# First loads, setup work and the order of the gathered adds in a two-layer audio tower

## The edit

Identity and token weights get a semaphore of their own and are loaded right behind the first input; TensorE's first wait is for these alone. The transposes of the bias rows and of Wq stand behind the first product, ScalarE's copies of the rows before the first embedding. VectorE's first setup part stands behind the first statistics, GpSimd's scaling of the keys behind the first norm. The gathers are issued choice by choice (k outside, piece s inside), each choice has its own semaphore, and the adds wait choice by choice. The diff, without an empty table `FILL` and the loop over it that emits nothing:

```diff
@@ -374,6 +378,7 @@
 
         x_in, const_in, wts_in, exp_in, peer_in = (sem("x_in"), sem("const_in"), sem("wts_in"), sem("exp_in"),
                                                    sem("peer_in"))
+        first_in = sem("first_in")
         setup_v, setup_p, setup_pe, setup_a, v_set = (sem("setup_v"), sem("setup_p"), sem("setup_pe"),
                                                       sem("setup_a"), sem("v_set"))
         out_done, xs_zero = [sem(f"out_done{i}") for i in range(4)], sem("xs_zero")
@@ -381,7 +386,7 @@
 
         xs_out, w_in = sem("xs_out"), [sem(f"w_in{i}") for i in range(RING)]
         x_ld, ys_out, g_in = ([sem(f"x_ld{i}") for i in range(2)], [sem(f"ys_out{i}") for i in range(2)],
-                              sem("g_in"))
+                              [sem(f"g_in{i}") for i in range(TOPK)])
         rt_mask, rt_count, rt_tiles, rt_rank, rt_slots, rt_pick, rt_rows = (
             sem("rt_mask"), sem("rt_count"), sem("rt_tiles"), sem("rt_rank"), sem("rt_slots"), sem("rt_pick"),
             sem("rt_rows"))
@@ -474,7 +479,8 @@
                 sp.dma_start(dst, src).then_inc(wts_in, 16)
 
             load_x(0)
-            const(ident[:, :], a["c_ident"])
+            sp.dma_start(ident[:, :], a["c_ident"]).then_inc(first_in, 16)
+            sp.dma_start(act_raw[:, 0:4, :], a["L0_tok_W"].rearrange("d (j k) -> d j k", k=128)).then_inc(first_in, 16)
             for name, src in (("tok_b", "L0_tok_b"), ("tb", "L0_attn_tb"), ("cb", "L0_attn_cb"),
                               ("aw", "L0_attn_aW"), ("frb", "L0_attn_frb"), ("ffb", "L0_attn_ffb"),
                               ("bq", "L1_attn_bq"), ("bk", "L1_attn_bk"), ("bv", "L1_attn_bv")):
@@ -487,7 +493,6 @@
                           a[src].rearrange("(o d) -> o d", o=1))
             const(rows[0:SH * FC, :], a["L1_ffn_se_b1"].rearrange("e (c f) -> (e c) f", f=128))
             const(ab[:, :], a["L0_attn_ab"].rearrange("(o d) -> o d", o=1))
-            const(act_raw[:, 0:4, :], a["L0_tok_W"].rearrange("d (j k) -> d j k", k=128))
             const(act_raw[:, 4:8, :], a["L0_ffn_Wq"].rearrange("(j r) d -> r j d", r=128))
             wts(tw[:, :, :], a["L0_attn_tW"].rearrange("i d n -> d i n"))
             wts(cw[:, :, :], a["L0_attn_cW"].rearrange("i d n -> d i n"))
@@ -552,7 +557,8 @@
                 _, bl, _, n = BATCHES[b]
                 t = XB * (x - RB_BASE[bl])
                 if t == 0 and bl >= 2:
-                    sp.wait_ge(g_in, 16 * XDMAS * (BLOCKS[bl - 2][-1] + 1))
+                    for landed in g_in:
+                        sp.wait_ge(landed, 16 * NSUB * (BLOCKS[bl - 2][-1] + 1))
                 sp.wait_ge(dn_out, b + 1)
                 sp.dma_start(ys_dram[bl % 2][TS * t:TS * (t + n), :].rearrange("(t p) d -> p t d", p=TS),
                              ybuf[:, x % 2, 0:n, :]).then_inc(ys_out[x % 2], 16)
@@ -578,16 +584,20 @@
                 n = src.shape[0]
                 return pe.transpose(o, src, ident[0:n, 0:n])
 
-            pe.wait_ge(const_in, N_CONST[0])
-            tr(B0[:, 0:NROWS], rows[:, :]).then_inc(setup_pe, 1)
+            pe.wait_ge(first_in, 32)
             for j in range(4):
                 ins = tr(B1[:, 128 * j:128 * j + 128], act_raw[:, j, :])
             ins.then_inc(setup_pe, 1)
-            for j in range(4):
-                ins = tr(B2[:, 128 * j:128 * j + 128], act_raw[:, 4 + j, :])
-            ins.then_inc(setup_pe, 1)
-
-            pe.wait_ge(setup_a, 2)
+
+            pe.wait_ge(setup_a, 1)
+
+            def setup_rows():
+
+                pe.wait_ge(const_in, N_CONST[0])
+                tr(B0[:, 0:NROWS], rows[:, :]).then_inc(setup_pe, 1)
+                for j in range(4):
+                    ins = tr(B2[:, 128 * j:128 * j + 128], act_raw[:, 4 + j, :])
+                ins.then_inc(setup_pe, 1)
 
             def setup_rest():
 
@@ -943,6 +953,8 @@
                         patch_pieces(g, i)
                 if (g := at("product")) is not None:
                     patch_product(g)
+                    if g == 0:
+                        setup_rows()
                 for i in range(2):
                     if (g := at(f"ln_in_a{i}")) is not None:
                         ln_in(A, g, i)
@@ -1042,13 +1057,14 @@
             pool.memset(t8[:, :, :], -1.0).then_inc(setup_p, 1)
 
             pool.wait_ge(setup_p, 1)
-            pool.wait_ge(setup_v, 1)
-            pool.tensor_tensor(kn[:, :], kn[:, :], nhalf[0:PK, 0:2], ALU.pow).then_inc(setup_p, 1)
-            pool.wait_ge(setup_p, 2)
-            for i in range(2):
-                ins = pool.tensor_tensor(keys2[:, 2 * i:2 * i + 2, :], keys[:, 2 * i:2 * i + 2, :],
-                                         spread(kn, PK, 2, HALF), ALU.mult)
-            ins.then_inc(setup_p, 1)
+            def setup_keys():
+                pool.wait_ge(setup_v, 1)
+                pool.tensor_tensor(kn[:, :], kn[:, :], nhalf[0:PK, 0:2], ALU.pow).then_inc(setup_p, 1)
+                pool.wait_ge(setup_p, 2)
+                for i in range(2):
+                    ins = pool.tensor_tensor(keys2[:, 2 * i:2 * i + 2, :], keys[:, 2 * i:2 * i + 2, :],
+                                             spread(kn, PK, 2, HALF), ALU.mult)
+                ins.then_inc(setup_p, 1)
 
             links = [0]
 
@@ -1130,7 +1146,7 @@
 
             def fetch(g, i):
 
-                (s, k), bl = divmod(i, TOPK), BLOCK_OF[g]
+                (k, s), bl = divmod(i, NSUB), BLOCK_OF[g]
                 n = SUBS[s][1]
                 if i == 0:
                     for r in range(2):
@@ -1138,7 +1154,7 @@
                     after(pool, out_sum, NSUB * g)
                 u = NSUB * BLOCKS[bl].index(g) + s
                 pool.indirect_dma_start(gbuf[0:n, s, k, :], None, ys_dram[bl % 2],
-                                        bass.IndirectOffsetOnAxis(slot[0:n, bl % 2, u, k:k + 1], 0)).then_inc(g_in, 16)
+                                        bass.IndirectOffsetOnAxis(slot[0:n, bl % 2, u, k:k + 1], 0)).then_inc(g_in[k], 16)
 
             def scatter(bl, g, i):
 
@@ -1173,6 +1189,8 @@
                 for i in range(2):
                     if (g := at(f"ln_a{i}")) is not None:
                         ln(A, g, i)
+                        if g == 0 and i == 0:
+                            setup_keys()
                     if (g := at(f"ln_b{i}")) is not None:
                         ln(B, g, i)
                 if (g := at("probs_a")) is not None:
@@ -1201,12 +1219,14 @@
         @block.scalar
         def _(ae):
             ae.wait_ge(setup_pe, 1)
-            ae.copy(cols[:, :], B0[:, 0:NROWS])
-            ae.mul(identW[:, :], ident[:, :], WSCALE)
-            ae.mul(hcols[:, :], B0[:, 0:NROWS], 0.5).then_inc(setup_a, 1)
-            ae.wait_ge(setup_pe, 2)
             ae.copy(wtokT[:, :, :].rearrange("p j d -> p (j d)"), B1[:, :]).then_inc(setup_a, 1)
-            ae.wait_ge(setup_a, 2)
+
+            def setup_cols():
+                ae.wait_ge(setup_pe, 2)
+                ae.copy(cols[:, :], B0[:, 0:NROWS])
+                ae.mul(hcols[:, :], B0[:, 0:NROWS], 0.5)
+                ae.mul(identW[:, :], ident[:, :], WSCALE).then_inc(setup_a, 1)
+                ae.wait_ge(setup_a, 2)
 
             def setup_rest():
                 ae.wait_ge(setup_pe, 4)
@@ -1422,6 +1442,8 @@
                     if (g := at(f"pieces{i}")) is not None:
                         pieces(g, i)
                 if (g := at("embedded")) is not None:
+                    if g == 0:
+                        setup_cols()
                     embedded(g)
                 for i in range(2):
                     if (g := at(f"norm_a{i}")) is not None:
@@ -1510,20 +1532,21 @@
                 dve.wait_ge(v_set, chain[0])
 
             dve.wait_ge(setup_p, 1)
-            dve.wait_ge(wts_in, N_WTS[0])
-            set_link(dve.tensor_tensor(sq[0:PK, 0:2 * HALF], keys[:, 0:2, :].rearrange("p c k -> p (c k)"),
-                                       keys[:, 0:2, :].rearrange("p c k -> p (c k)"), ALU.mult))
-            set_link(dve.tensor_reduce(kn[:, :], sq[0:PK, 0:2 * HALF].rearrange("p (c k) -> p c k", k=HALF), AX, ALU.add))
-            dve.tensor_scalar(kn[:, :], kn[:, :], 1e-24, None, ALU.max).then_inc(setup_v, 1)
-
-            dve.wait_ge(setup_pe, 3)
-            set_link(dve.tensor_copy(wqcT[:, :], B2[:, :]))
-            for t in (wqcT, bqc):
-                set_link(dve.tensor_reduce(bqm[:, :], heads(t, 128), AX, ALU.add))
-                set_link(dve.tensor_scalar(bqm[:, :], bqm[:, :], 1.0 / QD, None, ALU.mult))
-                set_link(dve.tensor_tensor(heads(t, 128), heads(t, 128), spread(bqm, 128, H, QD), ALU.subtract))
-            dve.sem_inc(setup_v, 1)
-            dve.tensor_scalar(merge16[:, :, :], merge[:, :, :], 1.0 / WSCALE, None, ALU.mult)
+            def setup_first():
+                dve.wait_ge(wts_in, N_WTS[0])
+                set_link(dve.tensor_tensor(sq[0:PK, 0:2 * HALF], keys[:, 0:2, :].rearrange("p c k -> p (c k)"),
```

(24 more changed lines are left out.)

## The program it belongs to

```python
h = tok(x)                                   # 92 patches of 16x32 values -> 128, W: 128x512
h = h + L0_attn(layernorm(h))                # gated layers (tW, cW), scores, softmax, gates ffW, frW
h = h + L0_ffn(layernorm(h))                 # product-key experts: Wq, keys0, keys1, top 16 of 4096
h = h + L1_attn(layernorm(h))
x = layernorm(h)
gate_probs = softmax(x @ gate_w.T)
top_v, top_i = top_k(gate_probs, 4); top_v = softmax(top_v)
routed = sum over e of combine[:, e] * mlp_e(x)     # 16 experts, 4 chosen per token
shared = (mlp_0(x) + mlp_1(x)) / 2
h = h + routed + shared                      # 32 sequences x 92 tokens x 128
```

## Where the time went without the edit

| | |
|---|---|
| time, median of 3 runs | 1353.42 us (1350.69 to 1354.23) |
| the profiled execution | 1348.17 us, its span 1346.3 us |
| PE busy | 1101.7 us (82%) |
| DVE busy | 924.7 us (69%) |
| ACT busy | 657.1 us (49%) |
| POOL busy | 737.2 us (55%) |
| mean granted clock of TensorE | 0.855 |
| chain that ended last | DVE 35%, PE 29%, POOL 19%, issue 7%, ACT 6%, DMA 3% |

### Its profile

The page is one execution under the profiler, slowest core; times in us unless marked ns, Lnnn a source line. Parts: engine busy times, 40 slices in busy tenths (PEclk is TensorE's granted clock), DMA queues, the critical chain, the costliest instruction groups (busy, mean ns, idle before and its releaser), DMA issues.

```text
span 1346.3 us, 24865 instructions
## 1 busy us (share of the span) xinstructions
PE 1101.7 (82%) x7523; PEld 864.1 (64%) x7523; DVE 924.7 (69%) x5871; ACT 657.1 (49%) x1656; POOL 737.2 (55%) x927
## 2 busy tenths in 40 slices
PE   3567678787788898899887988898978998997992
PEld 2334454565456777677666766777766787986882
DVE  1139986997798778977898599858993699613011
ACT  1233214442534467456644466656544674674561
POOL 1026134511567367146778773347787887666753
PEclk8566559685968898989898989998988999997996
DMA  4600000000002334143314543144146564765792
GB/s 104 184 0 10 3 1 1 12 1 1 1 11 83 110 105 137 41 126 109 92 58 120 152 126 96 57 138 114 57 133 186 162 192 154 239 207 152 246 301 75
DMA packets 96654, 137.91 MB, mean 102 GB/s; under 512 B 9285, under 2 KB 71176, under 8 KB 96520
## 3 DMA queue, kind: packets, MB, share of 16 engines
q0 software_dynamic: 30336, 100.85, 24.3%
q1 hardware_dynamic: 66184, 35.47, 9.4%
HBM read 112.76 MB, written 23.53 MB: 101 GB/s over the span
## 4 chain that ended last, share of the span: by engine, by line
DVE 35%; PE 29%; POOL 19%; issue 7%; ACT 6%; DMA 3%; SPq 0%; POOLq 0%; DVEq 0%; ACTq 0%
PE bank L575 26%; POOL gbuf L1140 5%; DVE idx L1625 4%; POOL wbuf L1164 3%; PE bank L579 3%; POOL xs_dram L1154 3%; DVE idx L1607 3%; DVE sc L1613 3%; DVE hot L1675 3%; DVE cand L1637 2%; DVE top L1619 2%; DVE hot L1682 1%; DMA wbuf<-in_c_experts_dram,wrow 1%; DVE best L1634 1%; DVE cand L1646 1%
## 5 line engine op out<-in xcount | busy, mean ns | idle before, releaser
L1401 ACT ACTIVATE hid<-bank,wbuf 128x128 f32<-128x128 f32 x672 | 192.8, 380 | 73.2 <-PE bank L575 72.8
L575 PE MATMUL bank<-xTs,wbuf 128*128 128x128 f32 x1344 | 197.3, 294 | 8.6 <-DMA wbuf<-in_c_experts_dram,wrow 8.0
L1164 POOL DMA_INDIRECT wbuf<-in_c_experts_dram,wrow x168 | 170.8, 1017 | 59.8 <-issue 33.8
L575 PE MATMUL bank<-wbuf,hid 128*128 128x128 f32 x1344 | 188.6, 286 | 6.7 <-ACT ybuf L1413 5.1
L575 PEld LDWEIGHTS bank<-xTs,wbuf 128*128 128x128 f32 x1344 | 179.0, 206 | 23.0 <-issue 13.9
L575 PEld LDWEIGHTS bank<-wbuf,hid 128*128 128x128 f32 x1344 | 173.0, 201 | 12.9 <-ACT hid L1401 6.3
L1154 POOL DMA_INDIRECT xs_dram<-xtok,slot x96 | 101.7, 1059 | 35.6 <-issue 27.1
L1140 POOL DMA_INDIRECT gbuf<-ys_dram,slot x96 | 94.1, 980 | 46.7 <-issue 39.2
L1804 DVE SCALAR_TENSOR_TENSOR otile<-gbuf,wk,otile 128x128 f32<-128x128 f32 (+1 forms) x96 | 33.2, 400 | 102.6 <-DMA gbuf<-ys_dram,slot 101.8
L1547 DVE BATCH_NORM_STATS2 bn<-bank 128x6 f32<-128x128 f32 (+1 forms) x96 | 22.2, 286 | 103.7 <-PE bank L579 103.3
L1129 POOL TENSOR_TENSOR cw_<-cw_,zr 128x432 f32<-128x432 f32 (+1 forms) x24 | 24.8, 1034 | 97.9 <-DVE zr L1657 97.7
(11 more groups left out here) (266 smaller groups left out, 2679.0 us busy)
## 6 DMA issues: line engine op xcount, KB each, us to landing
xbuf<-xs_dram SPq DMA_DIRECT2D x39, 256.0 KB, 4.6
ys_dram<-ybuf SPq DMA_DIRECT2D x39, 256.0 KB, 2.8
xs_dram<-gbuf SPq DMA_DIRECT2D x2, 2432.0 KB, 16.2
xin<-in_x_dram SPq DMA_DIRECT2D x8, 372.0 KB
wbuf<-in_c_experts_dram,wrow POOLq DMA_INDIRECT x168, 5.1
xs_dram<-xtok,slot POOLq DMA_INDIRECT x96
gbuf<-ys_dram,slot POOLq DMA_INDIRECT x96
w<-in_L_ffn_se_w_dram SPq DMA_DIRECT2D x2, 512.0 KB
```

Of the source, the lines that this page charges most:

```text
L575: return pe.matmul(o, lhsT, rhs, start=start, stop=stop)
L1164: pool.indirect_dma_start(wbuf[:, r % RING, :], None, a["c_experts"], bass.IndirectOffsetOnAxis(wrow[:, bl % 2, t:t + 1], 0)).then_inc(w_i ...
L1401: ins = ae.activation(hid[:, k % 3, f, :], UP[k % 2][:, 128 * f:128 * f + 128], ACT.Gelu, bias=bias)
```

## Measured

Change in run time: -0.83%.

| | before | after |
|---|---|---|
| time, median | 1352.92 us (1346.17 to 1354.53, 8 runs) | 1340.47 us (1338.72 to 1342.17, 8 runs) |
| ratio to before | 1 | 0.9917, 95% interval 0.9898 to 0.9935 |
| profiled execution, its span | 1348.17 us, 1346.3 us | 1341.99 us, 1340.2 us |
| PE, DVE, ACT, POOL busy, us | 1101.7, 924.7, 657.1, 737.2 | 1097.4, 924.4, 657.1, 741.1 |
| mean granted clock of TensorE | 0.855 | 0.860 |

The kernel is faster by 11.2 us by the ratio (0.0083 x 1352.92; interval 8.8 to 13.8). The two profiled spans differ by only 6.1 us: the runs of before spread over 8.4 us, and its profiled run is a quick one while that of after is its third slowest of eight. So the traces are used for where time is won or lost, and the timed runs for how much.

A forecast was written before the change was run, and what follows sets the result against it. One dependence chain was taken to set the pace at both ends, a mesh of four engines in the middle. Start 4.8 plus adds 2.7 and 2.7 gave 10.2 us off 1353.4: predicted 1343 us, range 1338 to 1349.5.

The forecast's parts named there:

- 2.7 us at each: Gathers: nine of twelve adds run while later gathers land, minus 2.7 us at the end and again at 1205.22.
- The start: Kernel start: token weights issued at about 2.7 instead of 7.25 us, TensorE 5.2 us earlier; net 4.6 to 5 us.
- The copies moved behind the first product: Between first product and embedding: row transpose and ScalarE copies add 0.9 us; four transposes instead of nine ahead save 0.3.
- The work moved off the path: VectorE's setup behind the first statistics: ends near 23.5 us, before its next group 0 work near 28.5, so costs nothing.
- the start's lead: From start to kernel end: most of the start's gain arrives, as no engine waits for an absolute time after setup loads.
- The sign of being wrong: Earlier start changes granted clock or queue interleaving; TensorE's chain share grows by over 2.5%: 1356 us; slower had chance 0.04.
- The sum: Whole kernel: 4.8 + 2.7 + 2.7 = 10.2 us, 0.75%, from 1353.4 to about 1343 us.

The follow-up runs named there:

- the repeat: The kernel after the change, unaltered, timed once more beside the kernel before on the same chip: 1340.79 us, ratio 0.9933 (0.9911 to 0.9954).

## Review

### Why the prediction came out right in sum and wrong at the start

**The main cause.** The gain comes mostly from VectorE adding the gathered rows of choices 0 to 2 while GpSimd still issues and the DMA engines still land the later ones. With the gathers changed alone the kernel took 1344.19 us against 1350.70 (ratio 0.9957, interval 0.9937 to 0.9977), 5.8 us. With the whole change but all waits ahead of the first add it took 1347.70 (0.9968), 4.7 to 6.9 us more than with the waits choice by choice (0.9933 and 0.9917), so neither the new order nor the four semaphores do it by themselves. The gain sits at two places. At the end, last gather to end of the span is 6.0 us where it was 8.5. Near 1205 us, where the next group's gathers wait for the same buffer, last gather to next gather is 6.7 us (7.35 with the gathers alone) where it was 9.8. With the waits put together again these are 8.9 and 9.85 us. The forecast had said 2.7 us at each, by nine adds of 0.3 us that leave the chain: right in mechanism, and in size to within a microsecond. The path between the places was not quite rigid. Over the traces (three with the old waits, five with the new) the time from the last gather before 1205 us to the point near 1237 where VectorE waits for all gathers fell from 37.8 to 33.9 us in the mean, 3.9 us; from there to the kernel's last gather it rose from 100.4 to 101.8; from there to the end it fell from 8.7 to 6.0. That nets 5.2 us. What took back the 1.4 us isn't shown.

**The start.** The forecast took 4.8 us off, by letting the token weights, issued at 2.95 instead of 7.25 us, take the 4.96 us that another load had taken behind them. This step failed: the token weights took 8.23 us, TensorE started at 11.23 instead of 12.66 us, and the embedding was stored 0.15 us earlier (0.9, 1.2 and 1.8 us in three other runs with this order of loads). With the start changed alone the kernel took 1349.06 us against 1350.70, ratio 0.9982 (0.9964 to 1.0001): between nothing and 4.9 us. The step was read off a load issued at 7.65 us, 6.9 us behind the input, when most of the input had moved (by the rates of the trace some 0.41 of the 0.46 MB issued first had moved by 8 us, an estimate). The token weights now queue right behind the 372 KB input of 93 rows. With the input issued third, they landed 2.8 us behind their issue, and the input 10.78 us behind its own, so that TensorE stood idle for it until 12.57; where the input is issued first, the traces don't show its landing. While the input was under way with next to nothing beside it, the DMA share was 0.20, about 3 of 16 engines. With the input cut into rows 0 to 79 and 80 to 92 the share was 0.89, the token weights took 3.53 us behind it, TensorE started at 5.68 us and the embedding was stored at 15.60 us. So neither of the two orders tried brought the 5 us, and the input cut in two did, with nothing else changed: what the forecast missed is how slowly this one load moves and that it holds up those behind it.

**The copies moved behind the first product (token weights by input).** The forecast charged them 0.9 us and gave 0.3 us for fewer transposes ahead. In the run after, TensorE's start to the product's start took 4.67 us for 4.96, which is the 0.3, and from the product's end to the embedding 0.76 us for 0.04, so the charge was 0.7. What took the rest of the 1.43 us was the product itself, 5.28 us for 4.43 in the same eight instructions; in the other traces with the new start they took 4.13, 4.53, 5.09, 5.12 and 5.17 us, and with the old one 4.77. That looks like a spread of runs, but as four of six are above 5 us with the new start and neither of two with the old, a price of the change isn't excluded. The forecast held this product constant.

**The work moved off the path.** That VectorE's and GpSimd's setup costs nothing behind the first norm held: the statistics still follow the transposes at once, and the setup is done before the first gated layer needs it. It also gave nothing here, as VectorE had been free within 0.04 us of need. But with the input cut in two the statistics began at 16.88 us, and VectorE's setup work in its old place ran until 23.25, so there it would have held up a faster start; no run tried that.

**Would the start's lead reach the end?** The forecast assumed that most of it would. The experiment that really started 5.6 us earlier ended 2.9 us earlier than the unaltered kernel (ratios 0.9905 and 0.9933, overlapping intervals). In the pair of traces the lead was whole at 320 us and gone by 757. The traces of four kernels with this start and the uncut input give the same picture, but the two-piece load has only one trace. The intervals hold a lead that arrives whole and one that is lost, so the assumption remains open.

**The sign of being wrong.** The forecast feared that TensorE's share of the chain would grow by over 2.5% and bring 1356 us. It read 33% in one trace after the change and 30% in another, for 29% before, and the kernel was faster in both comparisons; the mean granted clock was 0.860 and 0.858 for 0.855. A share of the chain that moves by 3 points between executions of one kernel is no such sign.

**The sum.** Forecast 10.2 us; measured 11.2 us (8.8 to 13.8), in the repeat 9.1 (6.2 to 12.0). The parts alone add up to 8.2 us. The total was met with some luck: the start's term of 4.8 us was twice the 2.4 us that the start gave alone, by a step that failed, and the width of the intervals covers what is missing. Whether the two parts give a few us more together than alone is open.

### What to carry to other kernels

Where an engine consumes what a sequence of loads brings, give each stage of the sequence its own semaphore and order the loads so that a stage is usable as a whole: here it takes nine of twelve adds off the chain, wherever the last landing or the reuse of the buffer bounds. Before a load is moved forward, look at what is ahead of it in the same queue, and at the DMA share while that runs: here a share near 0.2 with one large load under way was the sign that its shape, not its place, was to be changed. Whether a lead at the start of a long interleaved schedule reaches its end is to be timed, not assumed: here 5.6 us at the start were 2.9 us at the end, within the noise.

### What the runs showed of the hardware

The input's load of 93 rows and 372 KB moved at 62 to 65 GB/s at a DMA share of 0.20 to 0.21, and cut into 80 and 13 rows the same bytes with the loads beside them moved at 226 GB/s and a share of 0.89. The load holds up those behind it on its queue: the token weights, with 128 rows, took 8.23 us behind it (7.4, 7.7 and 8.4 in three other runs), 3.53 us behind the two pieces and 2.8 us ahead of it, from issue to landing, which fits with some of their engines being those that the input keeps busy, although no row here lists the engines one by one.

The same TensorE work at the same place took different times from run to run: the eight instructions of the first product from 4.13 to 5.28 us in eight traces, and one pair of matmuls of 512 columns near 72 us 2.07 us in the run before and 1.12 us in the run after. For the pair the granted clock shows it: 0.50 (1.2 GHz) from 72.42 to 74.40 us in the run before and 1.00 (2.4 GHz) from 72.12 to 73.20 in the run after. During the first product it reads 1.00 in every run, so it doesn't show what spreads there. Over the first 100 us it was 0.66 and 0.68.
